# VectorE's gating moved between two operands of a fast matrix product, and two weight sums given to GpSimd

### Which function is being tuned?

```python
x = x + _L0_cond_ref(x, ...)   # quantized weight plus a rank-64 update
x = x + _L1_cond_ref(x, ...)   # base weight, and gated experts (rank 16, top 2 of 8)
x = x + _L2_cond_ref(x, ...)   # base weight, bias, and a rank-16 adapter of the sample
x = x + _L3_cond_ref(x, ...)   # a weight matrix of the sample: w = weight[adapter_ids]

# L1, the part that stays token by token:
logits = einsum('btd,ed->bte', x, Wr) + one_hot(language) * 5.0
topw, topi = top_k(logits, 2)
gates = sum(one_hot(topi) * softmax(topw)[..., None], axis=-2)
h = einsum('btd,erd->bter', x, A)
lora_out = einsum('bter,bte,eor->bto', h, gates, B)
return base + 2.0 * lora_out
```

### What was edited?

GpSimd forms the sums S4 and S3, which VectorE formed before. VectorE splits S2 before the gating and S4 in the middle of it, while ScalarE forms the Exp. ScalarE's h2 copies and Exp move behind S2 and around S4. The operand A12 is split ahead of the gates' halves, and A22 ahead of h2's. TensorE turns h2 and the gated h one product later, and adds h2 into PSUM bank 6 instead of bank 5.

```diff
 # GpSimd
+            def sums(g):
+                pool.wait_ge(e_add, 4 * g + 2)
+                pool.tensor_tensor(s4_whole, weight[0][1], s2_whole, ALU.subtract).then_inc(e_add, 1)
+                if g:
+                    for i in range(4):
+                        pool.wait_ge(y_out[i], 16 * 2 * g)
+                pool.wait_ge(e_add, 4 * g + 3)
+                pool.tensor_tensor(s3_whole, weight[0][0], weight[1][0], ALU.subtract).then_inc(e_add, 1)
             def group(g, last):
+                sums(g)
                 for j in range(2):
                     for k in range(KT):
                         w3_identity(g, j, k)
 # ScalarE, group
                 split_x(g, "T3")
-                (h2_tok copies, Exp)
                 split_weight(g, "S2")
                 keep(0, x3_sum[0][0], 0)
                 (bs_half copies)
+                (h2_tok copies)
                 split_weight(g, "S4")
+                (Exp)
                 keep(2, x3_sum[1][1], 4)
                 split_x(g, "T4")
                 split_weight(g, "S3")
                 keep(0, x3_sum[0][1], 0)
+                split_weight(g, "A12")
                 (gt_hi, h2_sum)
-                split_weight(g, "A12")
+                split_weight(g, "A22")
                 (h2_k high halves)
-                split_weight(g, "A22")
 # VectorE, gating
                 assert n[0] == GATE_DV
+                split_weight(g, "S4")
                 dve.wait_ge(e_exp, g + 1)
 # VectorE, group
                 split_weight(g, "S1")
-                dve.tensor_tensor(s4_whole, weight[0][1], s2_whole, ALU.subtract).then_inc(e_add, 1)
+                split_weight(g, "S2")
                 gating(g)
                 split_x(g, "T3")
-                split_weight(g, "S2")
-                (waits for y_out)
-                dve.tensor_tensor(s3_whole, weight[0][0], weight[1][0], ALU.subtract).then_inc(e_add, 1)
-                split_weight(g, "S4")
                 (bs low halves)
                 split_x(g, "T4")
                 split_weight(g, "S3")
+                split_weight(g, "A12")
                 (gt_lo, h2_sum)
-                split_weight(g, "A12")
-                (h2_k low half)
                 sum_block(0, x3_sum[1][1], x3_sum[1][1])
                 split_weight(g, "A22")
+                (h2_k low half)
 # TensorE, group
                 block_product(g, 2, False)
+                pe.wait_ge(c_copy, 4 * g + 2)
+                block_product(g, 3, False)
                 turn_h2(g)
                 turn_g(g)
-                pe.wait_ge(c_copy, 4 * g + 2)
-                block_product(g, 3, False)
-                h2_add(g)
                 pe.wait_ge(c_copy, 4 * g + 3)
                 block_product(g, 4, False)
-                pe.wait_ge(h2_summed, 2 * (g + 1))
+                h2_add(g)
                 block_product(g, 5, True)
```

More of the change, by code:

```diff
@@ L809, in group @@
                 split_x(g, "T3")
[L810 to L816, removed]
                 split_weight(g, "S2")
@@ L822, in group @@
                     act.activation(bs_half[h], bs_raw[:, h * 512:(h + 1) * 512], ACT.Copy).then_inc(bs_hi1, 1)
+                act.wait_ge(tok_done, g + 1)
+                act.wait_ge(h2_clear, 1)
+                for j in range(2):
+                    act.activation(h2_tok[:, 2 * j:2 * j + 2, R2 * j:R2 * (j + 1)],
+                                   tok[:, 2 * j:2 * j + 2, NOW_AT[j]:NOW_AT[j] + R2], ACT.Copy).then_inc(h2_tok_done, 1)
                 split_weight(g, "S4")
+                act.wait_ge(gate, GATE_STEPS * g + GATE_DV)
+                act.activation(gw[:, 1, :], gw[:, 0, :], ACT.Exp).then_inc(e_exp, 1)
                 act.wait_ge(prod, NP * g + 2)
@@ L1180, in group @@
                 split_weight(g, "S1")
-                dve.tensor_tensor(s4_whole, weight[0][1], s2_whole, ALU.subtract).then_inc(e_add, 1)
+                split_weight(g, "S2")
                 gating(g)
                 split_x(g, "T3")
-                split_weight(g, "S2")
-                if g:
-                    for i in range(4):
-                        dve.wait_ge(y_out[i], 16 * 2 * g)
-                dve.tensor_tensor(s3_whole, weight[0][0], weight[1][0], ALU.subtract).then_inc(e_add, 1)
-                split_weight(g, "S4")
                 for h in range(2):
@@ L1200, in group @@
                 for i in range(2):
-                    dve.scalar_tensor_tensor(out=h2_sum, in0=ps[32 * i:32 * (i + 1), 5, :], scalar=2.0, in1=h2_sum,
+                    dve.scalar_tensor_tensor(out=h2_sum, in0=ps[32 * i:32 * (i + 1), 6, :], scalar=2.0, in1=h2_sum,
                                              op0=ALU.mult, op1=ALU.add).then_inc(h2_summed, 1)
                     dve.wait_ge(h2_summed, 2 * g + i + 1)
-                split_weight(g, "A12")
-                dve.wait_ge(h2_hi_done, 2 * (g + 1))
-                minus(h2_k[64:96, :], h2_sum, h2_k[0:32, :]).then_inc(h2_done, 1)
                 dve.wait_ge(prod, NP * g + 5)
@@ L1211, in group @@
                 split_weight(g, "A22")
+                dve.wait_ge(h2_hi_done, 2 * (g + 1))
+                minus(h2_k[64:96, :], h2_sum, h2_k[0:32, :]).then_inc(h2_done, 1)
                 split_w3(g, 0, 0)
@@ L1453, in h2_add @@
                 pe.wait_ge(gt_done, g + 1)
+                pe.wait_ge(h2_turned, 4 * (g + 1))
                 for j in range(2):
                     cols = slice(2 * j * P, 2 * (j + 1) * P)
-                    pe.matmul(ps[0:64, 5, cols], br_now[:, j, :], gt_hi[:, cols], start=j == 0, stop=False,
+                    pe.matmul(ps[0:64, 6, cols], br_now[:, j, :], gt_hi[:, cols], start=j == 0, stop=False,
                               skip_group_check=True)
-                    ins = pe.matmul(ps[0:32, 5, cols], br_now[:, j, 0:2 * R2], gt_lo[:, cols], start=False, stop=True,
+                    ins = pe.matmul(ps[0:32, 6, cols], br_now[:, j, 0:2 * R2], gt_lo[:, cols], start=False, stop=True,
                                     skip_group_check=True)
```

### What did one profiled run look like?

The page is one execution under the profiler, slowest core; times in us unless marked ns, Lnnn a source line. Parts: engine busy times, 40 slices in busy tenths (PEclk is TensorE's granted clock), DMA queues, the critical chain, the costliest instruction groups (busy, mean ns, idle before and its releaser), DMA issues.

```text
span 655.9 us, 10322 instructions
## 1 busy us (share of the span) xinstructions
PE 645.9 (98%) x3992; PEld 594.0 (91%) x3992; DVE 499.7 (76%) x645; ACT 364.9 (56%) x549; POOL 91.0 (14%) x120
## 2 busy tenths in 40 slices
PE   9999999999999998899999999999999999999997
PEld 8899989999999998899889999889999888999886
DVE  6899899879970649866888956888975978974753
ACT  6674674961911443644665754665664766563553
POOL 2320225005010010001221001212001212000010
PEclk9999999999999999799999999999999999999999
DMA  9763112121021002022674113575213476002372
GB/s 292 199 189 93 37 34 63 33 62 36 1 62 67 1 1 88 1 71 67 206 244 145 65 35 95 178 253 172 66 33 97 131 267 203 2 1 65 122 229 98
DMA packets 46020, 67.32 MB, mean 103 GB/s; under 512 B 3604, under 2 KB 32020, under 8 KB 45972
## 3 DMA queue, kind: packets, MB, share of 16 engines
q1 hardware_dynamic: 40900, 58.28, 28.3%
q10 hardware_dynamic: 5072, 8.39, 3.6%
HBM read 58.27 MB, written 8.39 MB: 102 GB/s over the span
## 4 chain that ended last, share of the span: by engine, by line
PE 95%; DVE 3%; issue 0%; ACT 0%; POOL 0%; POOLq 0%; DVEq 0%; ACTq 0%
PE ps L1260 29%; PE ps L1262 29%; PE ps L1261 29%; PE ps L1403 3%; PE ps L1271 1%; PE ps L1432 1%; PE ps L1405 1%; DVE e_both L897 1%; PE ps L1356 1%; DVE x_both L897 0%; DVE e_mid_w L1178 0%; DVE e_both_w L1176 0%; DVE e_mid_w L1181 0%; PE ps L1448 0%; ACT e_both L683 0%
## 5 line engine op out<-in xcount | busy, mean ns | idle before, releaser
L1260 PE MATMUL ps<-e_both,ring_hi 128*128 128x384 f32 (+3 forms) x384 | 133.5, 348 | 0.0
L1262 PE MATMUL ps<-e_both,ring_lo 128*128 128x384 f32 (+3 forms) x384 | 133.4, 347 | 0.0
L1261 PE MATMUL ps<-x_both,e_both 128*128 128x256 f32 x448 | 126.5, 282 | 0.0
L897 DVE TENSOR_TENSOR e_both<-raw,e_both 128x512 fp32r<-128x512 f32 x128 | 89.6, 721 | 43.6 <-ACT e_both L771 43.2
L771 ACT ACTIVATE e_both<-raw 128x512 fp32r<-128x512 f32 x128 | 78.9, 628 | 69.9 <-PE ps L1262 69.5
L1260 PE MATMUL ps<-e_both,e_mid 128*128 128x512 f32 (+2 forms) x288 | 110.6, 384 | 0.0
L1262 PE MATMUL ps<-e_both,e_mid 128*128 128x512 f32 (+2 forms) x288 | 110.6, 384 | 0.0
L1261 PE MATMUL ps<-e_both,e_mid 128*128 128x512 f32 (+2 forms) x288 | 110.5, 384 | 0.0
L587 POOL TENSOR_TENSOR raw<-raw,ident 128x128 f32<-128x128 f32 x64 | 42.3, 663 | 359.6 <-DMA raw<-w_t 359.6
L1261 PEld LDWEIGHTS ps<-x_both,e_both 128*128 128x128 f32 x448 | 85.7, 191 | 0.0
L1262 PEld LDWEIGHTS ps<-e_both,ring_lo 128*128 128x128 f32 x384 | 72.1, 188 | 5.7
(11 more groups left out here) (175 smaller groups left out, 1278.1 us busy)
## 6 DMA issues: line engine op xcount, KB each, us to landing
raw<-w_t SPq DMA_DIRECT2D x64, 512.0 KB, 4.3
w_w<-x_t SPq DMA_DIRECT2D x16, 512.0 KB, 3.9
w_w<-w SPq DMA_DIRECT2D x15, 512.0 KB, 4.1
y<-tmp ACTq DMA_DIRECT2D x30, 256.0 KB, 3.5
e_both_w<-w_t SPq DMA_DIRECT2D x5, 512.0 KB, 7.9
e_both_w<-w_t SPq DMA_DIRECT2D x4, 384.0 KB, 6.4
e_mid_w<-bs SPq DMA_DIRECT2D x24, 64.0 KB, 3.0
e_mid_w<-b_cat SPq DMA_DIRECT2D x4, 128.0 KB, 6.2
```

Source lines behind the costliest of these rows:

```text
L897: return dve.tensor_tensor(out, whole, hi.bitcast(F32), ALU.subtract)
L1260: pe.matmul(out, a[0], b_[0], start=start, stop=False, **kw)
L1261: pe.matmul(out, a[0], b_[1], start=False, stop=False, **kw)
L1262: return pe.matmul(out, a[1], b_[0], start=False, stop=stop, **kw)
```

### How long did it take before?

| | before |
|---|---|
| time, median of 3 | 656.89 us |
| the profiled execution's own time, and its span | 657.64 us, 655.9 us |
| PE (TensorE matmul) busy | 645.9 us, 98% |
| DVE (VectorE) busy | 499.7 us, 76% |
| ACT (ScalarE) busy | 364.9 us, 56% |
| POOL (GpSimd) busy | 91.0 us, 14% |
| POOL L587, add of 128x128, 64 times | 42.3 us, mean 663 ns |
| POOL L547, add of 128x128 in the first phase, 15 times | 34.4 us, mean 2303 ns |

### What was expected?

TensorE, busy for 98% of the span, was taken to set the time. From 656.9 us, 7.8 us came off (5.0 wait, 2.8 clock) and 0.4 us was charged: 649.5 us, 8 in 10 between 648.2 and 653.0.

### Did it help?

Change in run time: +0.54%.

The kernel after takes 660.73 us (median of 5, 660.19 to 660.82) against 656.89 us before: ratio 1.0054, 95% interval 1.0043 to 1.0065. Forecast were 649.5 us, between 648.2 and 653.0.

The account below looks back on a forecast made before the run.

Parts of the forecast that it names:

- TensorE's 5.0 us wait goes, and with it the fall of the clock, 7.8 us in all: First token group: TensorE's 5.0 us wait before the S2 product goes, plus 2.8 us of lowered clock behind it.
- The new order comes in time in the later groups, S3 by about 0.6 us: Later groups: gating starts some 8 us later, yet S4, T3 and S3 precede TensorE, S3 by about 0.6 us.
- GpSimd's sums take 4 to 6 us: GpSimd's two 128x2048 sums: estimated at 4 to 6 us each, with over 10 us available.
- If GpSimd slows VectorE beside it, some tenths per group, 0.4 us: VectorE beside GpSimd's sums: S3 may come late by some tenths in each of four groups, charged with 0.4 us.
- The way to the other side that was named: GpSimd's sums several times as long, S4 or S3 4 us late per group, clock halved: about 676 us; slower 0.07.

### Why was the prediction wrong: VectorE stood still while GpSimd summed?

**The main cause.** A subtraction or addition of VectorE with both operands in SBUF, issued behind a GpSimd sum that reads SBUF, did not run beside it; it stood until that sum had ended. A half of a split, 1.23 us by itself, took 5.66 us beside the sum of S4, and ended 1.08 us after it. With both sums replaced by fills of the same places, and nothing else changed, the kernel took 649.93 us instead of 660.73. These 10.8 us are what the sums on GpSimd cost: 7.9 us of waits of TensorE; about 1.7 us of clock (granted 0.87 and 0.70 over two stretches of 4 us: 4 x 0.13 + 4 x 0.30); and some 0.2 us that each of six pauses costs beyond its listed length (the later groups take 1.2 us longer than before for a listed wait of 0.97). They outweigh the 7.0 us that the new order gains by the same run (656.89 - 649.93), and 3.8 us of loss are left. That loss lies in the later groups: from the start of the first group's weight sums to those of the second it is 102.6 us before, 102.2 after and 94.9 with the fills, and for each later group 101.0, 102.2 and 101.0. With the same new order and both sums formed by VectorE, so with nothing left out, it took 652.46 us.

The Trainium skill, in "SBUF — State Buffer", section "Who interferes with whom", states this rule: a VectorE instruction with two SBUF inputs contends with a GpSimd instruction that reads SBUF, not with one that only writes it, and whichever is issued second is blocked until the first is done. The traces agree on each point: in the kernel after 5.66 us for the half issued behind the sum and 1.23 us for the one issued ahead of it, with the fills 2.36 us for two halves, and with the sums on GpSimd in the old order an unchanged 0.78 us for the addition with an operand in PSUM.

**"TensorE's 5.0 us wait goes, and with it the fall of the clock, 7.8 us in all": right for the new order without the sums.** With GpSimd's sums replaced by fills the span was 648.1 us against 655.9, 7.8 us less, the granted clock was 1.0, and no wait was left behind the first phase. By the medians it is 7.0 us, since the profiled execution of before, from which spans are read, lay 0.75 us above its median.

**"The new order comes in time in the later groups, S3 by about 0.6 us": right.** With the new order and both sums on VectorE no later group waited, and the kernel took 652.46 us. In the first group that kernel waited 1.9 us, as both sums then lie ahead of S2 and of the gating. The slack of S3, forecast at 0.6 us, comes out at some 0.5 us from the kernel after (below).

**"GpSimd's sums take 4 to 6 us": right, and it was the wrong question.** They took 5.4 to 5.7 us by the profile, and S4 and S3 were ready when ScalarE wanted them. The size was in part a guess: sixteen times the 0.46 us of a 128x128 addition is 7.4 us, and no row showed how much of the 0.46 us is fixed. The length mattered for what it did to VectorE.

**"If GpSimd slows VectorE beside it, some tenths per group, 0.4 us": the step that failed.** The term was there and was sized at 0.4 us; the sums' hold on VectorE measured 10.8 us (660.73 with the sums, 649.93 with fills). I took it for a small lengthening of VectorE's operations, where each is held for what remains of a GpSimd instruction. What that costs depends on what is held:
- In the later groups (times of the second) S4's sum held S1's second half (6.77 us for the two halves), but the slot for S2's high half was free only at 362.5, so nobody waited. S3's sum ended at 364.7 and made S2's halves 1.2 us longer (3.59 us for 2.36). The first gating additions took 0.3 us more beside one of GpSimd's 128x128 additions. These 1.5 us used up S3's slack, and TensorE waited 0.97 us, which puts the slack at some 0.5 us.
- In the first group VectorE has no idle time there. S4's sum delayed S1 (1.14 us of wait), and S3's delayed S2 (2.54 us). The gating and S3's split were late behind both (1.34 us; with S4's sum alone it is 1.26).

With S4's sum kept on GpSimd and S3's left out the kernel took 652.91 us: S4's sum costs 3.0 us, in the first group only, and S3's on top of it 7.8 us.

**The way to the other side that was named** had GpSimd's sums slow to several times their length, S4 or S3 4 us late in each group and the clock halved each time, 676 us. The sign came true and the mechanism did not: the sums were in time, each later group waited 0.97 us, and the clock stayed at 1.0 there. A hint stood in the trace before: 128x128 additions of GpSimd took 0.46 us undisturbed and 2.30 us in the mean in the first phase. One of them, with VectorE's rows beside it:

```profile
66.45 3.48 POOL L547 TENSOR_TENSOR w_w<-w_w,ident 128x128 f32<-128x128 f32 x1 [14.19 <-DMA w_w<-w]
```

```profile
67.25 2.35 DVE L958 TENSOR_TENSOR w_w<-w_w,raw 128x1024 f32<-128x1024 f32 x2
69.53 1.48 DVE L897 TENSOR_TENSOR ring_lo<-w_w,ring_hi 128x1024 fp32r<-128x1024 f32 x1
```

It ended at 69.93, 0.33 us after VectorE's pair (67.25 + 2.35 = 69.60), and VectorE's next instruction took 1.48 us where 1.22 is usual. By these ends GpSimd stood for VectorE, and then VectorE for GpSimd. I read the mean as GpSimd being slow and not as two engines taking turns.

### What carries over to other kernels?

Before moving an operation to GpSimd, ask which VectorE instructions will be issued while it runs, and whether they read two SBUF operands: each may wait for its whole length. Here, freeing VectorE of 4.6 us of work per group cost 29.2 us in the old order. Place such work where VectorE is idle or has one operand in PSUM, measure the interval in which that holds, and let GpSimd fill or write rather than read where there is a choice. When an engine's instruction becomes longer beside another engine's, compare the two ends: if it ends with the other, or its own usual length later, it was blocked and not slowed.

### What did the runs show that was not expected?

- A very small instruction was held as a large one was: an addition on 128x16 grew from some 0.18 to 3.79 us with the sums on GpSimd in the old order.
- Busy time counts the standing: VectorE's rose from 499.7 to 508.0 us with 18 us less work, and only a row's least and most durations (1226 and 5655 ns) showed which instruction had stood.
- GpSimd's own rows include standing too. S4's sum is listed with 5.67 us from 251.31, but S1's first half, issued just ahead of it, ran until about 252.5; the rest, some 4.5 us, is an estimate of the sum alone. S3's sum gives the same: from the end of S1's second half at 258.06 to its own at 262.52 are 4.46 us. The Trainium skill, "GPSIMD Engine Reference", section "3.1 Elementwise — side-by-side cycle accounting", gives 4497 ns for an addition of 2048 fp32 elements per partition, and the trace agrees with it to that accuracy for these subtractions.
- Pauses of TensorE of 1.14, 1.26 and 1.44 us left the granted clock at 1.0; one of 2.54 us, which began 3.1 us after the end of one of 1.14, was followed by 0.87 and 0.70 in the stretches from 262 to 266 and from 266 to 270 us, and behind those of 5.0 us or more it was about 0.50.
